# Second half of the first convolution one segment earlier, y's copies and half a store ahead of the loads of x, output stored in two halves

## The chip, the cores and the metric

The kernel runs on one core of one Trainium2 chip. The metric is the device time of a whole execution in microseconds. Before the change the median of three runs is 3998.91 us (3985.33 to 4013.44). All later times in this text are microseconds unless marked otherwise.

## The reference

The input x is (32, 16, 256, 256) in fp32: 32 images, 16 channels. Two layers follow each other.

```python
# layer 0
y   = conv3x3_same(x, conv_w)                     # 16 -> 16 channels, no bias
h   = relu(einsum('bchw,kc->bkhw', y, w1) + b1)   # 16 -> 128 (hidden)
x1  = x + einsum('bkhw,ck->bchw', h, w2) + b2     # 128 -> 16
# layer 1
c1  = relu(conv3x3_same(x1, w1_) + b1_)
out = conv3x3_same(c1, w2_) + b2_ + x1
```

All of it is fp32. The kernel takes the first mix (16 to 128) in two parts: y and the weights are each written as a rounded high part (fp32r) and a low part, and `mix1_hi` and `mix1_lo` are both multiplied with a tile that holds y's high part on 16 partitions of each group of 32 and y's low part on the other 16.

## The kernel before

**Tiling.** The rows of all images are laid end to end in 4 stripes and cut into 129 blocks (`BLOCKS`) of 8 rows per stripe. One tile is 128 partitions by 4 x 512 fp32 (1 MB). The engines all run the same loop, `rounds(step)`, of 129 + 4 rounds, each on its own queue, held together by semaphores. In round n a block is at a different stage for each kind of work: the first convolution works on block n, the update that gives x1 on blocks n-1 and n-2, the second convolution on n-2, the third on n-3 and n-4.

**TensorE.** A round has eight segments, each followed by one `hidden` step of the first mix. Segment 1 is the update's second half of block n-2, segment 2 the first half of the first convolution (`conv0_`, half 0), segment 3 half 1 of the third convolution of block n-4 (`conv2_`), segment 4 half 1 of `conv0_`, segment 5 the update's first half of block n-1, segment 6 `conv1_` half 0, segment 7 `conv2_` half 0 of block n-3, segment 8 `conv1_` half 1. A convolution segment is 48 matmuls, an update segment 32, a hidden step 16 (8 each of ya or yb, alternating). The hidden step after segment 8 is the first that reads block n's y, and it waits until all eight copies of y's low part have landed (`y_copied`). A segment writes one of four pairs of PSUM banks, `seg_pair(i)`, and the hidden step behind it writes the pairs of this segment's two predecessors; `emptied` and `before_segment` hold the waits for that.

**ScalarE and VectorE.** After each half of `conv0_` ScalarE rounds PSUM into ya (`high`, L377) and copies ya to yb (`high_b`, L381); VectorE subtracts ya from PSUM into `y_low` (`low`, L427). Both evacuate one half of each hidden step (L372, L422). VectorE also makes x1 (`add_update`, L434) and the output (`add_x1`, L442).

**SyncE (SP) issues every DMA**, in this order in round n: four that turn x1 of block n-2 (256 KB each), the load `xr` of block n (1 MB), half 0 of x for block n+1 (1 MB, once `conv0_` half 0 is done), the store of block n-4 (1 MB, once both halves of the output are made), half 1 of x for block n+1 (1 MB, once `conv0_` half 1 is done), the eight copies of `y_low` into ya and yb (128 KB each, `copy_low`, L152 and L153, once `low` and `high_b` of half 1 are done), and four that turn c1 of block n-2 (256 KB each, after segment 8). x has one buffer per half, ya and yb two each, the output one, x1 three, so a store, a load or a copy that is late holds up its reader. GpSimd adds a bias to `xr` (L205).

Of the kernel before, what the change touches and what calls it, by code (L numbers as in the profile page):

```python
# [7 lines left out]
SIDE = 2  # L8
COLS = SIDE * W
P = 128  # L10
# [17 lines left out]
def exists(n):  # L28
    return 0 <= n < BLOCKS
# [18 lines left out]
def build_program(nc, xs, xr, conv0_w, conv1_w, conv2_w, mix1_w, mix2_w, mix1_b, x1_b, c1_b, out_b,  # L48
# [3 lines left out]
    with ExitStack() as ctx:  # L52
# [44 lines left out]
        xr_loaded = [sem(f"xr_loaded{i}") for i in range(2)]  # L97
        stored = sem("stored")
        cleared = sem("cleared")
# [37 lines left out]
        def _(sp):  # L137
# [7 lines left out]

            def store(n):
                sp.dma_start(out[bass.ds(n * P, P), :], out_sb[:].rearrange("p s w -> p (s w)")).then_inc(stored, 16)

# [12 lines left out]
            def step(n):  # L161
                if exists(n - 2):
                    sp.wait_ge(x1_ready, 4 * (n - 2) + 4)
                    turn(x1_sb[(n - 2) % X1_RING], x1_turned[n % 2], x1_turned[(n + 1) % 2], x1_copied)
                    if exists(n):
                        load_xr(n)
                if exists(n + 1):
                    sp.wait_ge(conv0_done, 2 * n + 1)
                    load_x(n + 1, 0)
                if exists(n - 4):  # L170
                    sp.wait_ge(out_ready, 2 * (n - 4) + 2)
                    store(n - 4)
                if exists(n):
                    if exists(n + 1):
                        sp.wait_ge(conv0_done, 2 * n + 2)
                        load_x(n + 1, 1)
                    sp.wait_ge(y_lo, 2 * n + 2)
                    sp.wait_ge(y_hi_b, 2 * n + 2)
                    copy_low(n)
                if exists(n - 2):  # L180
                    sp.wait_ge(c1_ready, 2 * (n - 2) + 2)
                    turn(c1_sb[n % 2], c1_turned[n % 2], c1_turned[(n + 1) % 2], c1_copied)
# [10 lines left out]
            rounds(step)  # L193
            sp.wait_ge(stored, 16 * BLOCKS)

# [17 lines left out]
        def _(pe):  # L213
# [50 lines left out]
            def emptied(n, i):  # L264

                if i < 1:
                    n, i = n - 1, i + 8
                if i == 1 and exists(n - 2):
                    pe.wait_ge(x1_ready, 4 * (n - 2) + 4)
                if i == 2 and exists(n):  # L270
                    pe.wait_ge(y_hi, 2 * n + 1)
                    pe.wait_ge(y_lo, 2 * n + 1)
                if i == 3 and exists(n - 4):
                    pe.wait_ge(out_ready, 2 * (n - 4) + 2)
                if i == 4 and exists(n):
                    pe.wait_ge(y_hi, 2 * n + 2)
                    pe.wait_ge(y_lo, 2 * n + 2)
                if i == 5 and exists(n - 1):
                    pe.wait_ge(x1_ready, 4 * (n - 1) + 2)
                if i == 6 and exists(n - 2):  # L280
                    pe.wait_ge(c1_ready, 2 * (n - 2) + 1)
                if i == 7 and exists(n - 3):
                    pe.wait_ge(out_ready, 2 * (n - 3) + 1)
                if i == 8 and exists(n - 2):
                    pe.wait_ge(c1_ready, 2 * (n - 2) + 2)
# [30 lines left out]
            def step(n):  # L316
# [5 lines left out]
                if exists(n):  # L322
                    before_segment(n, 2)
                    pe.wait_ge(x_loaded[0], 16 * n + 16)
                    conv0_(0, seg_pair(2))
                hidden(n, 2)
                if exists(n - 4):
                    before_segment(n, 3)
                    if exists(n - 3):
                        pe.wait_ge(c1_copied, TURN * (n - 2))  # L330
                    conv2_(n - 4, 1, seg_pair(3))
                hidden(n, 3)
                if exists(n):
                    before_segment(n, 4)
                    pe.wait_ge(x_loaded[1], 16 * n + 16)
                    conv0_(1, seg_pair(4))
                hidden(n, 4)
# [28 lines left out]
        def _(act):  # L366
# [22 lines left out]
            def step(n):  # L389
# [4 lines left out]
                if exists(n):  # L394
                    high_b(n, 0)
                relu_hidden(n, 3)
                if exists(n):
                    high(n, 1, seg_pair(4))
                relu_hidden(n, 4)
                if exists(n):  # L400
                    high_b(n, 1)
                relu_hidden(n, 5)
# [13 lines left out]
        def _(dve):  # L416
# [13 lines left out]
            def add_update(n, j, pair):  # L430
                q, k = j // 2, j % 2
                dve.wait_ge(upd_done, STRIPES * n + j + 1)
                dve.wait_ge(xb_ready, 2 * n + k + 1)
# [4 lines left out]
            def add_x1(n, k, pair):  # L438
                dve.wait_ge(conv2_done, 2 * n + k + 1)
                if k == 0 and exists(n - 1):  # L440
                    dve.wait_ge(stored, 16 * n)
                nc.vector.scalar_tensor_tensor(out_sb[:, 2 * k:2 * k + 2, :], banks[:, 2 * pair:2 * pair + 2, :],  # L442
# [3 lines left out]
            def step(n):  # L446
# [4 lines left out]
                if exists(n):  # L451
                    low(n, 0, seg_pair(2))
                relu_hidden(n, 2)
                if exists(n - 4):
                    add_x1(n - 4, 1, seg_pair(3))
                relu_hidden(n, 3)
                if exists(n):
                    low(n, 1, seg_pair(4))
                relu_hidden(n, 4)
# [106 lines left out]
```

## Time and profile before

| | |
|---|---|
| median of the runs | 3998.91 us (3985.33 to 4013.44, 3 runs) |
| the profiled execution's own time | 3986.92 us |
| its span | 3985.1 us |
| mean granted clock of TensorE | 0.988 of 2.4 GHz |
| busy share TensorE, VectorE, ScalarE, GpSimd | 95%, 57%, 48%, 19% |
| moved by DMA | 955.13 MB, 240 GB/s |

The span is from the first to the last instruction; the profiled execution's time is 1.8 us more than its span and 12 us under the median. Busy shares are of the span. An engine can be 95% busy and still not be at work at its own pace, because the ends of matmuls are modelled, so the start times of equal steps are the better measure.

### The profile page before, as it was taken

To read this page: it belongs to the slowest core of one execution; us is meant where nothing else is said; L and a number is where in the kernel's file an instruction comes from. 1 tells how busy PE (TensorE), PEld (TensorE's weight loads), DVE (VectorE), ACT (ScalarE), POOL (GpSimd) and SP (SyncE) were. 2 spreads that over 40 slices of the span, in tenths; PEclk is the share of its full clock that TensorE was granted. 3 is DMA by queue.
4 is the path that set the end of the run, shared out by engine and by line. 5 is a ranking of instruction groups with operands and counts; after the bars stand their busy time and mean duration, and the time that the engine had idled before them with its cause. 6 is when DMAs were issued, how large, how long until landed. Compare 5 with 4: busy or idle time off the path is not lost.

```text
span 3985.1 us, 117066 instructions
## 1 busy us (share of the span) xinstructions
PE 3771.0 (95%) x53664; PEld 1178.9 (30%) x53664; DVE 2270.9 (57%) x2068; ACT 1899.2 (48%) x1807; POOL 737.9 (19%) x266
## 2 busy tenths in 40 slices
PE   6999999999999999999999999999999999999997
PEld 1323233323333232232322233322323233223332
DVE  3555555555565565555555555655555555555553
ACT  3444444444455454444444444444444444444542
POOL 2211121121121121112111211211112112111210
PEclk8999999999999999999999999999999999999998
DMA  6888887888888888888888888888878788888874
GB/s 189 250 235 236 241 258 232 246 251 244 240 257 246 241 261 238 236 241 253 239 239 240 249 238 244 254 239 239 241 235 253 232 242 248 243 234 248 260 240 137
DMA packets 175446, 955.13 MB, mean 240 GB/s; under 512 B 42224, under 2 KB 42864, under 8 KB 75888
## 3 DMA queue, kind: packets, MB, share of 16 engines
q1 hardware_dynamic: 174960, 947.64, 79.9%
q8 instruction: 428, 7.01, 0.8%
q14 instruction: 58, 0.48, 0.0%
HBM read 406.41 MB, written 135.27 MB: 136 GB/s over the span
## 4 chain that ended last, share of the span: by engine, by line
PE 52%; DMA 23%; SPq 14%; ACT 9%; issue 1%; DVE 0%
PE banks L220 30%; DMA yb<-y_low 21%; PE banks L259 13%; PE banks L312 9%; SPq L152 7%; SPq L153 6%; ACT ya L377 3%; ACT hid L372 3%; ACT yb L381 3%; DMA c_turned<-c_sb 2%; ACT c_sb L386 0%; SPq L157 0%; SPq L158 0%; DMA x_sb<-xs 0%; DVE y_low L427 0%
## 5 line engine op out<-in xcount | busy, mean ns | idle before, releaser
L372 ACT ACTIVATE hid<-banks,mix_bias 128x1024 f32<-128x1024 f32 x1032 | 1150.7, 1115 | 1166.3 <-PE banks L312 1165.9
L422 DVE TENSOR_SCALAR hid<-banks,mix_bias 128x1024 f32<-128x1024 f32 x1032 | 1318.0, 1277 | 638.7 <-PE banks L312 638.7
L220 PE MATMUL banks<-x_sb,conv 64*32 64x510 f32 (+1 forms) x18576 | 1446.4, 594 | 9.3 <-DMA x_sb<-xs 8.0
L205 POOL TENSOR_SCALAR xr_sb<-xr_sb,x_bias_at 128x1024 f32<-128x1024 f32 x258 | 730.7, 2844 | 3161.6 <-DMA xr_sb<-xr 3161.6
L259 PE MATMUL banks<-hid,mix 128*32 128x512 f32 x8256 | 959.7, 606 | 0.0
L220 PE MATMUL banks<-c_sb,conv 64*32 64x510 f32 (+1 forms) x6192 | 727.0, 598 | 25.1 <-DMA c_turned<-c_sb 21.1
L220 PE MATMUL banks<-c_turned,conv 64*32 64x510 f32 (+1 forms) x6192 | 726.9, 598 | 0.0
L220 PE MATMUL banks<-x_turned,conv 64*32 64x510 f32 (+1 forms) x6192 | 718.6, 592 | 0.0
L427 DVE TENSOR_TENSOR y_low<-banks,ya 128x1024 fp32r<-128x1024 f32 x258 | 316.0, 1225 | 588.1 <-ACT ya L377 588.1
L434 DVE SCALAR_TENSOR_TENSOR x_sb<-banks,x_keep,xr_sb 128x512 f32<-128x512 f32 x516 | 386.3, 749 | 234.9 <-PE banks L259 224.5
L220 PEld LDWEIGHTS banks<-x_sb,conv 64*32 64x32 f32 x18576 | 394.7, 106 | 391.9 <-issue 343.1
L386 ACT ACTIVATE c_sb<-banks,c_bias_at 128x1024 f32<-128x1024 f32 x258 | 287.4, 1114 | 446.5 <-PE banks L220 446.5
L442 DVE SCALAR_TENSOR_TENSOR out_sb<-banks,out_bias,x_sb 128x1024 f32<-128x1024 f32 x258 | 331.4, 1284 | 238.9 <-PE banks L220 230.9
L377 ACT CAST ya<-banks 128x1024 fp32r<-128x1024 f32 x258 | 261.2, 1013 | 432.7 <-PE banks L220 432.6
L312 PE MATMUL banks<-ya,mix_hi 32*128 32x512 f32 x2064 | 261.9, 497 | 164.5 <-DMA yb<-y_low 160.5
L259 PEld LDWEIGHTS banks<-hid,mix 128*32 128x32 f32 x8256 | 245.4, 111 | 576.1 <-issue 542.2
L220 PEld LDWEIGHTS banks<-c_sb,conv 64*32 64x32 f32 x6192 | 191.2, 107 | 410.3 <-issue 410.3
L220 PEld LDWEIGHTS banks<-x_turned,conv 64*32 64x32 f32 x6192 | 188.2, 106 | 379.4 <-issue 379.4
L312 PEld LDWEIGHTS banks<-ya,mix_hi 32*128 32x128 f32 x2064 | 99.0, 182 | 602.4 <-issue 343.1
L312 PE MATMUL banks<-yb,mix_hi 32*128 32x512 f32 x2064 | 261.1, 496 | 9.5 <-DVE y_low L427 5.4
L381 ACT CAST yb<-ya 128x1024 fp32r<-128x1024 f32 x258 | 269.8, 1046 | 0.1
L312 PEld LDWEIGHTS banks<-yb,mix_hi 32*128 32x128 f32 x2064 | 98.8, 181 | 439.5 <-issue 435.9
(16 smaller groups left out, 816.7 us busy)
## 6 DMA issues: line engine op xcount, KB each, us to landing
x_sb<-xs SPq DMA_DIRECT2D x258, 1024.0 KB, 11.2
xr_sb<-xr SPq DMA_DIRECT2D x129, 1024.0 KB, 7.8
x_turned<-x_sb SPq DMA_DIRECT2D x516, 256.0 KB, 4.0
c_turned<-c_sb SPq DMA_DIRECT2D x516, 256.0 KB, 4.0
out<-out_sb SPq DMA_DIRECT2D x129, 1024.0 KB, 9.3
ya<-y_low SPq DMA_DIRECT2D x516, 128.0 KB, 6.7
yb<-y_low SPq DMA_DIRECT2D x516, 128.0 KB, 7.1
conv<-conv_w SPq DMA_DIRECT2D x2, 96.0 KB, 3.1
```

Source lines behind the costliest of these rows:

```text
L205: nc.gpsimd.tensor_scalar(xr_sb[n % 2][:, k::2, :], xr_sb[n % 2][:, k::2, :], x1_bias_at[:, 2 * n + k:2 * n + k + 1], None, ALU.add).then_ ...
L220: return nc.tensor.matmul(to[:, :, w], weights[rows, tap, :], src[:, :, r], start=(step == 0), stop=(step == 2))
L259: last = nc.tensor.matmul(bank(pair, j % 2, c), mix2[:, row, :], hid[(8 * n + 2 * j + row) % HID_RING][:, c, :], start=(row == 0), stop=(r ...
L312: last = nc.tensor.matmul(banks[:, 2 * ((pair + 1 + c // 2) % 4) + c % 2, :], weights[rows, :], tile[rows, j, :], start=(weights is mix1_h ...
L372: nc.scalar.activation(hid[m % HID_RING][:, 0:2, :], banks[:, 2 * pair:2 * pair + 2, :], ACT.Relu, bias=mix1_bias[:, 0:1]).then_inc(relu_a ...
L377: nc.scalar.copy(ya[n % 2][:, 2 * q:2 * q + 2, :], banks[:, 2 * pair:2 * pair + 2, :]).then_inc(y_hi, 1)
L381: nc.scalar.copy(yb[n % 2][:, 2 * q:2 * q + 2, :], ya[n % 2][:, 2 * q:2 * q + 2, :].bitcast(f32)).then_inc(y_hi_b, 1)
L386: nc.scalar.activation(c1_sb[n % 2][:, 2 * k:2 * k + 2, :], banks[:, 2 * pair:2 * pair + 2, :], ACT.Relu, bias=c1_bias_at[:, bass.ds(2 * n ...
L422: nc.vector.tensor_scalar(hid[m % HID_RING][:, 2:4, :], banks[:, 2 * pair:2 * pair + 2, :], mix1_bias[:, 0:1], 0.0, ALU.add, ALU.max).then ...
L427: nc.vector.tensor_tensor(y_low[:, 2 * q:2 * q + 2, :], banks[:, 2 * pair:2 * pair + 2, :], ya[n % 2][:, 2 * q:2 * q + 2, :].bitcast(f32), ...
L434: nc.vector.scalar_tensor_tensor(x1_sb[n % X1_RING][:, 2 * k + q, :], banks[:, 2 * pair + k, :], x1_keep[:, bass.ds(2 * n + k, 1)], xr_sb[ ...
L442: nc.vector.scalar_tensor_tensor(out_sb[:, 2 * k:2 * k + 2, :], banks[:, 2 * pair:2 * pair + 2, :], out_bias[:, 0:1], x1_sb[n % X1_RING][: ...
```

## The change

`conv0_` half 1 goes from segment 4 to segment 3 and `conv2_` half 1 of block n-4 from 3 to 4, with `high`, `high_b`, `low`, `add_x1` and the waits in `emptied` moved along. On SP the eight copies of y now stand right behind the load of `xr`; behind them half 1 of the store of block n-4, then both halves of x for block n+1, then half 0 of the store of block n-3, then the turns of c1. Each half of a store is 512 KB, has a semaphore of its own, and lands in an output tensor that is laid out in halves. `add_update` gets one more wait, on `out_ready` of the block whose x1 buffer it writes again.

```diff
--- before.py
+++ after.py
@@ -95,7 +95,7 @@
         weights_loaded = sem("weights_loaded")
         x_loaded = [sem(f"x_loaded{q}") for q in range(2)]
         xr_loaded = [sem(f"xr_loaded{i}") for i in range(2)]
-        stored = sem("stored")
+        stored = [sem(f"stored{k}") for k in range(2)]
         cleared = sem("cleared")
         mix1_split = sem("mix1_split")
         tables_ready = sem("tables_ready")
@@ -143,8 +143,9 @@
                 sp.dma_start(xr_sb[n % 2][:].rearrange("p s w -> p (s w)"), xr[bass.ds(n * P, P), :]
                              ).then_inc(xr_loaded[n % 2], 16)
 
-            def store(n):
-                sp.dma_start(out[bass.ds(n * P, P), :], out_sb[:].rearrange("p s w -> p (s w)")).then_inc(stored, 16)
+            def store(n, k):
+                sp.dma_start(out[bass.ds((2 * n + k) * P, P), :],
+                             out_sb[:, 2 * k:2 * k + 2, :].rearrange("p s w -> p (s w)")).then_inc(stored[k], 16)
 
             def copy_low(n):
                 for c in range(4):
@@ -164,19 +165,20 @@
                     turn(x1_sb[(n - 2) % X1_RING], x1_turned[n % 2], x1_turned[(n + 1) % 2], x1_copied)
                     if exists(n):
                         load_xr(n)
-                if exists(n + 1):
-                    sp.wait_ge(conv0_done, 2 * n + 1)
-                    load_x(n + 1, 0)
-                if exists(n - 4):
-                    sp.wait_ge(out_ready, 2 * (n - 4) + 2)
-                    store(n - 4)
-                if exists(n):
-                    if exists(n + 1):
-                        sp.wait_ge(conv0_done, 2 * n + 2)
-                        load_x(n + 1, 1)
+                if exists(n):
                     sp.wait_ge(y_lo, 2 * n + 2)
                     sp.wait_ge(y_hi_b, 2 * n + 2)
                     copy_low(n)
+                if exists(n - 4):
+                    sp.wait_ge(out_ready, 2 * (n - 4) + 2)
+                    store(n - 4, 1)
+                if exists(n + 1):
+                    sp.wait_ge(conv0_done, 2 * n + 2)
+                    for q in range(2):
+                        load_x(n + 1, q)
+                if exists(n - 3):
+                    sp.wait_ge(out_ready, 2 * (n - 3) + 1)
+                    store(n - 3, 0)
                 if exists(n - 2):
                     sp.wait_ge(c1_ready, 2 * (n - 2) + 2)
                     turn(c1_sb[n % 2], c1_turned[n % 2], c1_turned[(n + 1) % 2], c1_copied)
@@ -191,7 +193,8 @@
             for n in range(2):
                 load_xr(n)
             rounds(step)
-            sp.wait_ge(stored, 16 * BLOCKS)
+            for k in range(2):
+                sp.wait_ge(stored[k], 16 * BLOCKS)
 
         @block.gpsimd
         def _(pool):
@@ -270,11 +273,11 @@
                 if i == 2 and exists(n):
                     pe.wait_ge(y_hi, 2 * n + 1)
                     pe.wait_ge(y_lo, 2 * n + 1)
-                if i == 3 and exists(n - 4):
-                    pe.wait_ge(out_ready, 2 * (n - 4) + 2)
-                if i == 4 and exists(n):
+                if i == 3 and exists(n):
                     pe.wait_ge(y_hi, 2 * n + 2)
                     pe.wait_ge(y_lo, 2 * n + 2)
+                if i == 4 and exists(n - 4):
+                    pe.wait_ge(out_ready, 2 * (n - 4) + 2)
                 if i == 5 and exists(n - 1):
                     pe.wait_ge(x1_ready, 4 * (n - 1) + 2)
                 if i == 6 and exists(n - 2):
@@ -324,16 +327,16 @@
                     pe.wait_ge(x_loaded[0], 16 * n + 16)
                     conv0_(0, seg_pair(2))
                 hidden(n, 2)
+                if exists(n):
+                    before_segment(n, 3)
+                    pe.wait_ge(x_loaded[1], 16 * n + 16)
+                    conv0_(1, seg_pair(3))
+                hidden(n, 3)
                 if exists(n - 4):
-                    before_segment(n, 3)
+                    before_segment(n, 4)
                     if exists(n - 3):
                         pe.wait_ge(c1_copied, TURN * (n - 2))
-                    conv2_(n - 4, 1, seg_pair(3))
-                hidden(n, 3)
-                if exists(n):
-                    before_segment(n, 4)
-                    pe.wait_ge(x_loaded[1], 16 * n + 16)
-                    conv0_(1, seg_pair(4))
+                    conv2_(n - 4, 1, seg_pair(4))
                 hidden(n, 4)
                 if exists(n - 1):
                     before_segment(n, 5)
@@ -393,12 +396,12 @@
                 relu_hidden(n, 2)
                 if exists(n):
                     high_b(n, 0)
+                if exists(n):
+                    high(n, 1, seg_pair(3))
                 relu_hidden(n, 3)
                 if exists(n):
-                    high(n, 1, seg_pair(4))
+                    high_b(n, 1)
                 relu_hidden(n, 4)
-                if exists(n):
-                    high_b(n, 1)
                 relu_hidden(n, 5)
                 if exists(n - 2):
                     relu_c1(n - 2, 0, seg_pair(6))
@@ -429,6 +432,8 @@
 
             def add_update(n, j, pair):
                 q, k = j // 2, j % 2
+                if j == 0 and exists(n - X1_RING):
+                    dve.wait_ge(out_ready, 2 * (n - X1_RING) + 2)
                 dve.wait_ge(upd_done, STRIPES * n + j + 1)
                 dve.wait_ge(xb_ready, 2 * n + k + 1)
                 nc.vector.scalar_tensor_tensor(x1_sb[n % X1_RING][:, 2 * k + q, :], banks[:, 2 * pair + k, :],
@@ -437,8 +442,8 @@
 
             def add_x1(n, k, pair):
                 dve.wait_ge(conv2_done, 2 * n + k + 1)
-                if k == 0 and exists(n - 1):
-                    dve.wait_ge(stored, 16 * n)
+                if exists(n - 1):
+                    dve.wait_ge(stored[k], 16 * n)
                 nc.vector.scalar_tensor_tensor(out_sb[:, 2 * k:2 * k + 2, :], banks[:, 2 * pair:2 * pair + 2, :],
                                                out_bias[:, 0:1], x1_sb[n % X1_RING][:, 2 * k:2 * k + 2, :],
                                                ALU.add, ALU.add).then_inc(out_ready, 1)
@@ -451,11 +456,11 @@
                 if exists(n):
                     low(n, 0, seg_pair(2))
                 relu_hidden(n, 2)
+                if exists(n):
+                    low(n, 1, seg_pair(3))
+                relu_hidden(n, 3)
                 if exists(n - 4):
-                    add_x1(n - 4, 1, seg_pair(3))
-                relu_hidden(n, 3)
-                if exists(n):
-                    low(n, 1, seg_pair(4))
+                    add_x1(n - 4, 1, seg_pair(4))
                 relu_hidden(n, 4)
                 if exists(n - 1):
                     add_update(n - 1, 0, seg_pair(5))
@@ -556,10 +561,10 @@
     for name, a in arrays.items():
         arrays[name] = a = np.ascontiguousarray(a)
         args[name] = nc.dram_tensor(name, a.shape, mybir.dt.from_np(a.dtype), kind="ExternalInput").ap()
-    out = nc.dram_tensor("out", (BLOCKS * P, STRIPES * COLS), mybir.dt.float32, kind="ExternalOutput").ap()
+    out = nc.dram_tensor("out", (2 * BLOCKS * P, 2 * COLS), mybir.dt.float32, kind="ExternalOutput").ap()
     build_program(nc, out=out, **args)
     r = run_bass_kernel_spmd(nc, [arrays], core_ids=[0])
-    got = np.asarray(r.results[0]["out"]).reshape(BLOCKS, 2, 2, 2, CH, 2, 2, SIDE, W)
-    got = np.stack((got[:, 0], got[:, 1, ::-1]), 1)
-    got = got.transpose(6, 1, 0, 5, 2, 3, 7, 4, 8).reshape(STRIPES * PER_STRIPE, PITCH, SIDE, CH, W)[:, :H]
+    got = np.asarray(r.results[0]["out"]).reshape(BLOCKS, 2, 2, 2, 2, CH, 2, SIDE, W)
+    got = np.stack((got[:, :, 0], got[:, :, 1, ::-1]), 2)
+    got = got.transpose(6, 2, 0, 1, 3, 4, 7, 5, 8).reshape(STRIPES * PER_STRIPE, PITCH, SIDE, CH, W)[:, :H]
     return np.ascontiguousarray(got.transpose(0, 2, 3, 1, 4)).reshape(IMAGES, CH, H, W)
```

## Rows read from the trace of the kernel before

**Rows 1.** Page: the chain that ended last, by line.

```profile
PE banks L220 30%; DMA yb<-y_low 21%; PE banks L259 13%; PE banks L312 9%; SPq L152 7%; SPq L153 6%; ACT ya L377 3%; ACT hid L372 3%; ACT yb L381 3%; DMA c_turned<-c_sb 2%; ACT c_sb L386 0%; SPq L157 0%; SPq L158 0%; DMA x_sb<-xs 0%; DVE y_low L427 0%
```

**Rows 2.** Waits: engine, line, releaser: us in total, times, longest us.

```profile
PE banks L312 <- DMA yb<-y_low: 160.5, 119, 13.5
PE banks L220 <- DMA c_turned<-c_sb: 21.1, 11, 7.3
DVE out_sb L442 <- DMA out<-out_sb: 8.0, 2, 4.0
```

**Rows 3.** TensorE in order of time, one round: start, us, line, count, idle before.

```profile
2022.85 0.51 PE L312 MATMUL banks<-ya,mix_hi 32*128 32x512 f32 x4 [2.18 <-DMA yb<-y_low]
...
2027.08 0.51 PE L312 MATMUL banks<-yb,mix_hi 32*128 32x512 f32 x4
...
2027.75 2.80 PE L220 MATMUL banks<-x_sb,conv 64*32 64x512 f32 x48
2030.48 0.50 PE L312 MATMUL banks<-ya,mix_hi 32*128 32x512 f32 x4
...
2033.88 0.51 PE L312 MATMUL banks<-yb,mix_hi 32*128 32x512 f32 x4
...
2037.28 0.50 PE L312 MATMUL banks<-ya,mix_hi 32*128 32x512 f32 x4
...
2037.95 3.64 PE L259 MATMUL banks<-hid,mix 128*32 128x512 f32 x32
```

**Rows 4.** Line 312 of the whole trace: ns min/median/max, first and last start.

```profile
L312 PE MATMUL banks<-ya,mix_hi x2064: 463/496/792, 29.7 to 3927.9; 32*128 32x512 f32 x188
L312 PE MATMUL banks<-yb,mix_hi x2064: 464/496/791, 32.1 to 3931.3; 32*128 32x512 f32 x188
```

**Rows 5.** Two stretches, at and behind a long wait; PEclk is third from the end.

```profile
1533.80:1536.80 3.00, 0.14 (x8) 0.00 (x0) 0.00 (x0) 1.11 (x1) 0.00 (x0) 1.00 0.37 90
1537.80:1541.20 3.40, 3.40 (x20) 0.87 (x16) 1.30 (x2) 1.00 (x1) 0.00 (x0) 0.50 0.69 219
```

**Rows 6.** Chain in order of time, the round of rows 3: start, us, what.

```profile
2040.49 0.54 SPq L152
...
2045.58 8.41 DMA yb<-y_low
```

**Rows 7.** SP in order of time, the same round: start, us of the issue.

```profile
2029.96 1.13 SPq L159 DMA_DIRECT2D x_turned<-x_sb  x1
2031.13 0.59 SPq L143 DMA_DIRECT2D xr_sb<-xr  x1
2031.77 0.59 SPq L139 DMA_DIRECT2D x_sb<-xs  x1
2035.37 0.34 SPq L147 DMA_DIRECT2D out<-out_sb  x1
2037.45 0.33 SPq L139 DMA_DIRECT2D x_sb<-xs  x1
...
2054.96 1.18 SPq L159 DMA_DIRECT2D c_turned<-c_sb  x1
```

**Rows 8.** Issue to landing of yb<-y_low (L153), x_sb<-xs (L139), xr_sb<-xr (L143), c_turned (tile).

```profile
DMA to landing us min/median/max: 3.6/7.1/9.5
DMA to landing us min/median/max: 4.8/11.2/14.7
DMA to landing us min/median/max: 5.6/7.8/11.0
DMA to landing us min/median/max: 3.2/4.0/6.9
```

**Rows 9.** VectorE in order of time, the same round.

```profile
2032.85 1.27 DVE L422 TENSOR_SCALAR hid<-banks,mix_bias 128x1024 f32<-128x1024 f32 x1
```

**Rows 10.** Page: the DMA queue of the kernel, share of 16 engines last.

```profile
q1 hardware_dynamic: 174960, 947.64, 79.9%
```

**Rows 11.** Chain in order of time, head.

```profile
23.58 5.98 DMA yb<-y_low
```

## The prediction, made before the change was run

> **What bounds the kernel now.** I read the chain of waits first. A quarter to a third of it is one loop between TensorE and the copies of y: the copies' flight, 21%, and their issue on SP, 7% and 6% [rows 1]. The list of waits then says what TensorE itself lost: 160.5 us in 119 waits for the last copy of y, the longest 13.5 us, which is the one at the start [rows 2]. So 147.0 us lie in the body, a little over 1.1 us a round. Third, TensorE in order of time gives its own pace [rows 3]: from the hidden step at 2022.85 to the one at 2027.08, over an update segment, 4.23; from 2027.08 to 2030.48, to 2033.88, to 2037.28, over convolution segments, 3.40 each. A round has two of the first kind and six of the second, so without waits it would take 2 x 4.24 + 6 x 3.40 = 28.88. Fourth, the line of the hidden steps in the whole trace [rows 4]: the first of 1032 starts at 29.7, the last at 3931.3. At its own pace the 1031 steps between are 128 rounds and seven steps, 128 x 28.88 + 25.48 = 3722.1; measured are 3901.6. **179.5 us** are above the pace, 1.40 a round.
>
> 147.0 of these are the waits for y. The other 32.5 have two sources. Waits for the turned c1 are at most 21.1, and their longest, 7.3, lies in the tail behind the last hidden step, so 14 or less [rows 2]. And TensorE's clock: in the 3.00 us in which it stands waiting for y from 1533.80 on it is busy 0.14, and in the 3.40 us from 1537.80 on, soon behind the wait, the granted clock is 0.50, 1.2 GHz in place of 2.4 [rows 5]. Such a stretch costs 3.40 x 0.5 = 1.7 us of work. A longer wait for y is thus paid twice. If the waits go, the slow stretches behind them have no cause left.
>
> **The change part by part.** All times are those of the round in rows 3, in which the next hidden step that needs the copies would fall at 2022.85 + 28.88 = 2051.73.
>
> *The swap of segments 3 and 4.* Half 1 of the first convolution ends at 2033.88 in place of 2037.28, 3.40 earlier. Its rounding, subtraction and second cast follow at the same distance, because half 0 shows the same pattern behind segment 2. The number of matmuls is unchanged: 0 us on TensorE. The first copy was issued at 2040.49 and the last at 2045.58 [rows 6]; they become 2037.09 and 2042.18. The load of xr and the turns of x1, the last thing on SP ahead of them, are out at 2031.7 [rows 7], so SP is free.
>
> *The copies ahead of the loads of x.* Before, 4 MB were issued between 2031.13 and 2037.8 in front of the copies (xr, two halves of x, the store), on top of the 1 MB of turns just before [rows 7], and the last copy took 8.41 us to land [rows 6]. Now only the turns and xr are in front; xr's median landing of 7.8 [rows 8] puts it at 2038.9. The bounds of the last copy's flight are 3.6 (the shortest) and 9.5 (the longest, with the full queue) [rows 8]. At 3.6 it lands at 2045.8, at 9.5 at 2051.7, which is the due time itself. I take 4, near the lower end, since the queue ahead is 3 MB shorter, and land at 2046: **5.5 us early**, and even with the old 8.41 it would be 1.1 us early. The wait of 147.0 goes to 0, and with it the slow clock stretches.
>
> *What is late next.* The loads of x are now issued behind eight copies and half a store, at about 2042.8 + 0.4 = 2043.2 and 2043.8. They are due at segment 2 and 3 of the next round, 2027.75 + 28.88 = 2056.63 and 3.40 later [rows 3], 13.4 and 16.2 us after issue. Their flight was 4.8 to 14.7, median 11.2, in a queue that held the turns and xr, and the first half the store too [rows 8]; now most ahead of them has landed. I take 9, so 4 us early, at 0. Their cover is those 13.4 us; at 14.7 every time it would cost 1.3 a round. The turns of c1 keep their issue point, behind segment 8 (last issue 2054.96 [rows 7], while the copies landed at 2053.99 [rows 6], so 0.9 behind the hidden step). In a round without waits the engine no longer stands still behind segment 8 and the issue comes about 3 us behind the hidden step, at 2054.9. Their reader, half 1 of the third convolution, moves one segment later, to 2033.88 + 0.67 + 28.88 = 2063.43, against a flight of 3.2 to 6.9 [rows 8], so 2058 to 2062: in time by 1.6 even at the longest. Half a store (512 KB) is now in front of them. The x1 turns and xr have the same place and a shorter queue.
>
> *PSUM and VectorE.* The hidden relu on VectorE behind half 0 starts 2.37 behind that segment's end (2032.85 against 2030.48) and ends 3.64 behind [rows 3, 9]; behind half 1 it would end at 2033.88 + 3.64 = 2037.52, and segment 5, which needs that bank, starts at 2037.95 [rows 3]. The cover is 0.43, the same as segment 4 had before (2034.12 against 2034.55), and there it sufficed. `add_x1` follows with a whole update segment of room. The new wait of `add_update` on `out_ready` stands behind `add_x1` and a relu on the same engine, so it is met when it is reached: 0. Were the 0.43 gone, each tenth of a microsecond lost would be 13 us in all.
>
> *The store in halves.* One more issue of 0.34 [rows 7] on SP a round, which waits for `low` and for c1 anyhow, and one wait more for half 0's output in segment 7, at which the turns of c1 are not ready anyhow. 0 us. In the tail VectorE twice waited 4.0 for the whole store before it wrote the other half [rows 2]; these go, but they are largely beside TensorE's work: I take -1, bounds 0 and -8.
>
> A rule speaks against halving: the Trainium skill, DMA: Bandwidth & Descriptors, Rules for kernel authors, wants 1 MiB and more in a DMA for full bandwidth, and the page's part on the anatomy of one DMA gives a fixed cost of about 2.0 us each. By that the sum would be 129 x 2.0 = 258 us higher if each extra store stood on the path. The sum above goes by the queue: no wait for a store is in the body's list [rows 2], the turns, a quarter of the size, land in 4.0 [rows 8], and I keep 0.
>
> *Head.* The first copies landed 5.98 after the last issue at 23.58 [rows 11], behind 2 MB of x that now come later. At best the flight is 3.6 [rows 8], 2.4 less. But these loads are needed for block 1 soon after and start 10 us later: bounds -5 to +4, I take -2.
>
> **Sum.** 3986.9 (the profiled execution) - 179.5 - 2 - 1 + 4 for small waits and a few slow stretches that stay (of the 32.5 I give back an eighth) = **3808 us**. The bounds: all terms at their best, 3986.9 - 179.5 - 5 - 8 = 3794; leftovers of 0.3 a round, 3846. The profiled execution is 12.0 under the median of the runs; the spread of those (28 us) fits waits whose length differs. A kernel at TensorE's pace has less of that, so I expect runs near 3808 too, 191 under the median.
>
> **The rivals.**
>
> *Part of the wait stays or moves.* The copies land late in some rounds, or c1's turns do behind the half store. For it: the longest flights just meet the due times. Against it: the waits for c1's turns were 11 in 129 rounds, before they had 3.40 more. At half a microsecond a round, 3808 + 64 = 3872. Chance 0.10.
>
> *The DMA engines become the bound.* They work 0.799 x 3985.1 / 129 = 24.7 us a block [rows 10], 85% of a round of 28.88. If shorter rounds make packets slower, so that the work comes to 30.0, the time is 3808 + 128 x 1.1 = 3949. The 4.2 us to spare speak against it. With the page's 2.0 us for the extra store it would be 26.7, still under 28.88. Chance 0.03.
>
> *Slower: x comes late.* SP issues x 6 to 11 us later than before. The place is segment 2, in front of everything else on TensorE. If the flight is over 13.4, each microsecond over costs 128. At 15.4, 0.7 above the longest seen, the wait is 2.0 a round: 3808 + 256 = **4064**, and more with the clock behind it. It cancels the gain at a flight of 14.8 (1.4 a round) and is over 1% slower from about 15.2. For it: the longest flight of 14.7. Against: the median, and the shorter queue ahead. Chance 0.05; another 0.03 for a flight between 14.6 and 15.2, which ends within 1%.
>
> **How the numbers follow.** Forecast 0.79, partial 0.10, DMA bound 0.03, no change 0.03, slower 0.05. The first three are faster by over 1% of the median (40 us, about what a measurement of this kernel can tell from no change): 0.92. The range runs from 3794 to 3850, which holds the forecast and the lower half of the partial case.
>
> **What would show it.** Right: steps of 3.40 and 4.24 and rounds of 28.9 throughout, no wait of line 312 for yb in the body, the last copy issued 3.4 us earlier against segment 2 and landing in 4 to 5, a granted clock of 1.00 between head and tail. Wrong: a wait of line 220 for x_sb in segment 2 or 3 (the slower rival), one for c_turned in segment 4 (the partial one), a VectorE relu as releaser of segment 5 (the 0.43), or rounds that are still 30 with copies that land in time, which would mean that the pace and not the wait was misread.

## The result: 3793.7 us, and the profile after

| | before | after |
|---|---|---|
| median of the runs | 4005.07 us (4 runs) | 3793.66 us (3791.56 to 3797.19, 4 runs) |
| the profiled execution and its span | 3986.92, 3985.1 | 3792.67, 3790.8 |
| mean granted clock of TensorE | 0.988 | 0.995 |

The ratio is **0.948 (0.9441 to 0.9518)**, so the change saves 5.2%. 3808 was forecast; the measured median lies 0.3 us under the low end of the range, 3794. The mechanism was right, the size of three terms was not. One execution each of two experiments, e10_order_and_halves (7478.10) and d5_copies_late (5330.23), ran in a second, slower state and is left out of their medians below.

The page of the changed kernel, its busy shares, the granted clock in 40 slices, the DMA queue and the chain of waits:

```profile
PE 3739.1 (99%) x53664; PEld 1173.3 (31%) x53664; DVE 2281.4 (60%) x2068; ACT 1889.1 (50%) x1807; POOL 738.3 (19%) x266
...
PEclk8999999999999999999999999999999999999999
...
q1 hardware_dynamic: 193536, 947.65, 86.7%
...
PE 98%; DMA 1%; SPq 0%; ACT 0%; DVE 0%; issue 0%
PE banks L223 56%; PE banks L262 24%; PE banks L315 18%; DMA yb<-y_low 0%; DMA c_turned<-c_sb 0%; DMA x_sb<-xs 0%; SPq L154 0%; SPq L153 0%; SPq L191 0%; ACT hid L375 0%; ACT ya L380 0%; DVE y_low L430 0%; ACT c_sb L389 0%; DVE hid L425 0%; SPq L158 0%
```

Against [rows 1] the copies' flight has gone from 21% to nothing and the chain is TensorE's own work. The list of waits of the changed kernel (engine, line, releaser: us in total, times, longest) answers to [rows 2]:

```profile
PEld banks L262 <- DVE hid L425: 50.0, 129, 0.8
...
PE banks L315 <- DMA yb<-y_low: 11.9, 1, 11.9
PE banks L223 <- DMA c_turned<-c_sb: 11.6, 2, 7.3
PE banks L223 <- DMA x_sb<-xs: 8.1, 2, 6.6
...
PE banks L262 <- DVE hid L425: 1.0, 3, 0.4
```

Every wait of TensorE for a DMA that is left is in the head or the tail: one for y and two for x at the start, and two for c1's turns at the end. TensorE and SP in order of time, one round of the changed kernel:

```profile
2004.53 0.53 SPq L153 DMA_DIRECT2D ya<-y_low  x1
...
2009.09 0.59 SPq L154 DMA_DIRECT2D yb<-y_low  x1
2009.72 0.58 SPq L147 DMA_DIRECT2D out<-out_sb  x1
2010.34 2.10 SPq L139 DMA_DIRECT2D x_sb<-xs  x2
2017.24 0.34 SPq L147 DMA_DIRECT2D out<-out_sb  x1
2020.47 1.15 SPq L158 DMA_DIRECT2D c_turned<-c_sb  x2
...
2022.37 1.23 SPq L160 DMA_DIRECT2D c_turned<-c_sb  x1
```
```profile
2019.16 0.50 PE L315 MATMUL banks<-ya,mix_hi 32*128 32x512 f32 x4
...
2023.39 0.51 PE L315 MATMUL banks<-yb,mix_hi 32*128 32x512 f32 x4
...
2024.07 2.80 PE L223 MATMUL banks<-x_sb,conv 64*32 64x512 f32 x48
2026.79 0.51 PE L315 MATMUL banks<-ya,mix_hi 32*128 32x512 f32 x4
...
2027.47 2.80 PE L223 MATMUL banks<-x_sb,conv 64*32 64x512 f32 x48
2030.20 0.50 PE L315 MATMUL banks<-yb,mix_hi 32*128 32x512 f32 x4
```

The steps are 4.23 and 3.40 as in [rows 3], with no idle time at 2019.16, where the hidden step that needs the copies starts. How late each transfer may be is read from these rows and the flights (a flight is the time from issue to landing, a transfer is due when its reader would start). The issue-to-landing times of the changed kernel (yb<-y_low, x_sb<-xs, tile c_sb):

```profile
DMA to landing us min/median/max: 3.4/4.2/5.9
DMA to landing us min/median/max: 5.3/8.8/12.4
DMA to landing us min/median/max: 3.1/4.1/7.3
```

The last copy leaves at 2009.09 and is due at 2019.16: with 4.2, 5.9 us to spare. The first load leaves at 2010.34 and is due at 2024.07: with 8.8, 4.9 to spare. The last turn leaves at 2022.37 and is due in segment 4, at 2030.20 + 0.67 = 2030.87: with 4.1, 4.4 to spare, and 1.2 with the longest flight. Had its reader stayed in segment 3 (2027.47), 1.0 would be left with the median, and the longest flight would be 2.2 late. The 4.1 is the median of all four turns; that of the last turn alone is 4.8 in this trace, which leaves 3.7, or 0.3 with the reader in segment 3.

Where the 194.3 us of span went, by the first and last hidden step of the changed kernel, against [rows 4]:

```profile
L315 PE MATMUL banks<-ya,mix_hi x2064: 462/496/791, 28.2 to 3742.4; 32*128 32x512 f32 x188
L315 PE MATMUL banks<-yb,mix_hi x2064: 464/496/791, 30.7 to 3745.8; 32*128 32x512 f32 x188
```

Head: 29.7 to 28.2, -1.5. Body: 3901.6 to 3745.8 - 28.2 = 3717.6, -184.0. Tail behind the last hidden step: 53.8 to 45.0, -8.8.

### The profile page after: what moved, and what is told of

Same layout as the page of the kernel before. It is cut to its first block, busy times and chain, and to the rows that moved or that the text cites. A ratio compares the mean times of both kernels' runs of the same rounds, so it can differ in the third digit from the quotient of the medians.

```text
span 3790.8 us, 117322 instructions
## 1 busy us (share of the span) xinstructions
PE 3739.1 (99%) x53664; PEld 1173.3 (31%) x53664; DVE 2281.4 (60%) x2068; ACT 1889.1 (50%) x1807; POOL 738.3 (19%) x266
## 4 chain that ended last, share of the span: by engine, by line
PE 98%; DMA 1%; SPq 0%; ACT 0%; DVE 0%; issue 0%
PE banks L223 56%; PE banks L262 24%; PE banks L315 18%; DMA yb<-y_low 0%; DMA c_turned<-c_sb 0%; DMA x_sb<-xs 0%; SPq L154 0%; SPq L153 0%; SPq L191 0%; ACT hid L375 0%; ACT ya L380 0%; DVE y_low L430 0%; ACT c_sb L389 0%; DVE hid L425 0%; SPq L158 0%
## 5 line engine op out<-in xcount | busy, mean ns | idle before, releaser
L262 PE MATMUL banks<-hid,mix 128*32 128x512 f32 x8256 | 942.6, 597 | 1.0 <-DVE hid L425 1.0
```

What stands on the lines that cost most here:

```text
L262: last = nc.tensor.matmul(bank(pair, j % 2, c), mix2[:, row, :], hid[(8 * n + 2 * j + row) % HID_RING][:, c, :], start=(row == 0), stop=(r ...
```

## Experiments

The change has three edits: the swap of the segments (S), the copies in front of the loads of x (O), the store in halves (H). Seven runs and the kernel before make up all combinations. Each experiment was timed in 3 rounds beside the kernel before on the same chip, and its ratio is to that one (medians 4000.33 for e1 to e4, 3996.39 for e9 and e10). The rows were not all timed beside each other, so a difference of 0.2% between two of them is a hint and no more. Where the store stands goes with the edits: in e9 the swap makes the output's second half later, and the store was put behind the copies; in e2, e3 and e10 the store, or half 1 of it, stays in front of them.

| edits | run | median us | ratio to before (95%) |
|---|---|---|---|
| none | before | 4005.07 | 1 |
| H | e3_half_stores | 3892.69 | 0.9733 (0.9674 to 0.9792) |
| O | e2_copies_first | 4066.36 | 1.0172 (1.0112 to 1.0232) |
| S | e9_swap_alone | 4293.46 | 1.074 (1.0688 to 1.0793) |
| O, H | e10_order_and_halves | 4288.69 | 1.0718 (1.0667 to 1.0769) |
| S, O | e4_whole_store | 3801.19 | 0.950 (0.9452 to 0.9549) |
| S, H | e1_loads_first | 3801.59 | 0.9502 (0.9454 to 0.955) |
| S, O, H | after | 3793.66 | 0.948 (0.9441 to 0.9518) |

**Loads of x in front again.**

```diff
+                if exists(n + 1):
+                    for q in range(2):
+                        sp.wait_ge(conv0_done, 2 * n + q + 1)
+                        load_x(n + 1, q)
                 if exists(n):
                     sp.wait_ge(y_lo, 2 * n + 2)
                     ...
-                if exists(n + 1):
-                    sp.wait_ge(conv0_done, 2 * n + 2)
-                    for q in range(2):
-                        load_x(n + 1, q)
```

> The changed kernel, but both loads of x go out in front of the copies of y again (each as soon as its half of the first convolution is done); swap of segments and halved store stay. Theory S, the start of the copies decides (3.4 us earlier, against waits that averaged 1.1): the flight is again 7 to 9 us behind 4 MB, the last copy lands at most 9.5 behind its issue and just in time, so 3793 to 3805 us. Theory Q, the queue in front decides: most of the waits for y stay, 3880 to 3960.

3801.59 us, as theory S had it. The list of waits of this run has 8 waits of TensorE for y, 13.9 us of the 18.4 in the head, though the copies fly 7.2 us at the median and up to 9.9 (`yb<-y_low`, against 4.2 in the changed kernel):

```profile
PE banks L315 <- DMA yb<-y_low: 18.4, 8, 13.9
```
```profile
DMA to landing us min/median/max: 3.5/7.2/9.9
```

With the swap and the halves, the queue in front of the copies costs little; starting 3.4 us earlier is enough for y.

**Only the order on SP.**

```diff
-                if exists(n + 1):
-                    sp.wait_ge(conv0_done, 2 * n + 1)
-                    load_x(n + 1, 0)
                 if exists(n - 4):
                     sp.wait_ge(out_ready, 2 * (n - 4) + 2)
                     store(n - 4)
                 if exists(n):
-                    if exists(n + 1): ... load_x(n + 1, 1)
                     ...
                     copy_low(n)
+                if exists(n + 1):
+                    sp.wait_ge(conv0_done, 2 * n + 2)
+                    for q in range(2):
+                        load_x(n + 1, q)
```

> The kernel before with one edit: on SP the eight copies of y are issued in front of both loads of x; the whole store stays in front of them, and the segments stay where they were. Theory Q (queue): the last copy is issued 5 to 6 us ahead of its due time and lands in 4 to 5, so the waits go, 3795 to 3815, plus a few waits for x, which is now issued about 10 us ahead of its reader against a flight of 9: up to 3850. Theory S (start): without the swap the waits stay, 3950 or more.

4066.36 us: slower than before by 1.1 to 2.3%. Theory S has an open range that holds this time, but its reason, waits for y, is not the one. The wait for y in the body is gone, as theory Q said, but another has come (list of waits, then TensorE and SP in order of time, all of this run):

```profile
PE banks L218 <- DMA c_turned<-c_sb: 206.0, 111, 7.2
...
PE banks L310 <- DMA yb<-y_low: 15.5, 2, 11.9
```
```profile
2021.92 1.15 SPq L139 DMA_DIRECT2D x_sb<-xs  x2
2029.08 1.15 SPq L157 DMA_DIRECT2D c_turned<-c_sb  x2
...
2031.67 0.61 SPq L159 DMA_DIRECT2D c_turned<-c_sb  x1
```
```profile
2035.39 0.51 PE L310 MATMUL banks<-ya,mix_hi 32*128 32x512 f32 x4
...
2037.71 0.62 PE L218 MATMUL banks<-c_sb,conv 64*32 64x512 f32 x2 [1.58 <-DMA c_turned<-c_sb]
```

Both loads of x leave 7 us ahead of c1's turns, the last turn leaves at 2031.67, and segment 3 waits for it until 2037.71. The third convolution's half 1 stands in segment 3 and is due 4.4 us after that issue. Two things have changed for the last turn (medians in the traces of this run and of the kernel before): it flies 6.6 us in place of 4.0, and it leaves 3.3 us behind the hidden step in place of 2.3, because TensorE no longer stands still there for y.

**One load behind the turns.** To test that it is the load in front which delays them (against e2_copies_first):

```diff
                 if exists(n + 1):
                     sp.wait_ge(conv0_done, 2 * n + 2)
-                    for q in range(2):
-                        load_x(n + 1, q)
+                    load_x(n + 1, 0)
                 if exists(n - 2):
                     sp.wait_ge(c1_ready, 2 * (n - 2) + 2)
                     turn(c1_sb[n % 2], ...)
+                if exists(n + 1):
+                    load_x(n + 1, 1)
```

> As e2_copies_first (old segments, whole store, copies in front of the loads), but half 1 of x is loaded behind the turns of c1 in place of in front of them. Theory T: e2 is slow because 2 MB of x stand in front of c1's turns, whose reader (segment 3) comes 8.3 us behind the hidden step; with 1 MB less in front they land 2 to 3 us earlier, the wait for c_turned falls from 206 us to 0 to 60 and the time to 3800 to 3880; half 1 of x, issued 7 us ahead of its reader, may wait a little. Rival U: the wait comes from SP's issue times or from the chip's copies of 8 KB rows and stays over 150: 3980 or more.

4445.75 us, ratio 1.109 (1.1054 to 1.1126). The time was missed by far: x itself is now late in every round, up to 6.3 us. But the wait for c1's turns fell from 206.0 to 20.1, as theory T said of it, and their last turn flies 4.0 again at the median:

```profile
PE banks L219 <- DMA x_sb<-xs: 433.4, 128, 6.3
PE banks L219 <- DMA c_turned<-c_sb: 20.1, 28, 7.3
```

So x has no place behind the turns, and in front of them it makes them late unless their reader comes later.

**Only the halves.** (The store call as in the changed kernel; half 1 in the old place, half 0 in front of c1's turns.)

> The kernel before, only the store in two halves: half 1 in the old place of the store, half 0 in front of the turns of c1; each half has its own count. There is 0.5 MB less in front of the copies, about 1.6 us at 320 GB/s. If the queue in front is what makes the copies late, the waits fall from 1.1 to 0.2 or 0.3 us a round: 3820 to 3870. If halving does nothing for the copies: 3980 to 4010. If small transfers cost the queue, above 4010.

3892.69 us, 23 over the upper end. The waits of TensorE for y fell from 160.5 to 38.0 with 512 KB less in front of the copies (their median flight is 5.2 in place of 7.1), and 61.4 for c1's turns took part of their place:

```profile
PE banks L225 <- DMA c_turned<-c_sb: 61.4, 40, 7.2
...
PE banks L317 <- DMA yb<-y_low: 38.0, 33, 12.9
```

**The whole store kept.**

> The changed kernel with the store whole again, behind the copies, and one count: no half store in front of the turns of c1. If the halving carries none of the gain: 3793 to 3800. If it is needed because half 0 of the output (segment 7) waits for a store issued 6 us before: VectorE waits 0.5 to 2 us a round for it, and TensorE part of that: 3800 to 3900. The tail should show VectorE's two 4 us waits for the store again, 2 to 8 us of time.

3801.19 us. VectorE waits 300.9 us for the store (127 times, longest 4.3), nearly all of it where TensorE does not need it. The first and last hidden steps lie 3722.9 us apart, against 3717.6 in the changed kernel. The medians are 7.5 us apart, 0.2%, which two runs that were not timed beside each other do not settle.

**The swap alone.**

> The kernel before with the segments swapped and nothing else on purpose: loads of x in front of the copies, whole store with one count. (The store has to go behind the copies, since its second half is now made in segment 4.) If the swap is the part that carries the gain, by 3.4 us for the copies and 3.4 us for c1's turns: 3800 to 3830, VectorE waiting for the whole store as in e4_whole_store and TensorE hardly. If it needs one of the other two: 3850 or more.

Far slower, 4293.46 us. This was the largest surprise. The list of waits and VectorE and TensorE in order of time of this run:

```profile
DVE out_sb L442 <- DMA out<-out_sb: 735.9, 127, 8.1
...
PE banks L257 <- DVE hid L420: 45.7, 116, 0.4
```
```profile
2014.11 1.28 DVE L442 SCALAR_TENSOR_TENSOR out_sb<-banks,out_bias,x_sb 128x1024 f32<-128x1024 f32 x1 [4.95 <-DMA out<-out_sb]
2015.31 2.47 DVE L420 TENSOR_SCALAR hid<-banks,mix_bias 128x1024 f32<-128x1024 f32 x2
```
```profile
2015.49 0.51 PE L310 MATMUL banks<-ya,mix_hi 32*128 32x512 f32 x4 [1.54 <-issue]
...
2016.64 5.34 PE L257 MATMUL banks<-hid,mix 128*32 128x512 f32 x32 [0.41 <-DVE hid L420]
```

The swap makes the output's half 1 one segment later, and in this run the store stands behind the copies and both loads. It flies 9.6 us (median; 6.4 in e4), and half 0 of the next output, in segment 7, may not overwrite its buffer before. VectorE stands 5.8 us a round with two relus queued behind the wait. TensorE waits above all for the output itself, whose PSUM banks the next hidden step writes: the idle time of 1.54 that the row calls "issue" ends at 2015.49, 0.10 behind VectorE's output step (2014.11 + 1.28). 121 of the 125 idle times of this kind, 300.2 us in all, end 0.10 behind that step; the relus cost 45.7 more, and 79 stretches of 3.4 us at 1.2 GHz about 135. Either other edit removes this: halves let half 0 go by its own count, and the copies in front of the loads let the store go ahead of 2 MB.

**Order and halves without the swap.**

> All of the change but the swap: copies in front of the loads, store in halves, old segments. If c1's turns behind 2 MB of x against a reader in segment 3 are what makes e2_copies_first slow, half a store more in front of them makes it no better: 4050 to 4130, wait for c_turned 200 us or more. If the halves repair it as they repaired part of the kernel before: 3850 to 3950.

4288.69 us. The direction was right and the size short: the wait for c1's turns is 349.9 us in 122 waits, against 206.0 with the whole store in front of the copies. Both loads of x and half a store are in front of the turns here, and the last turn flies 7.6 us at the median.

**The slower rival's place, tried.** Loads of x behind half 0 of the store in the changed kernel:

```diff
-                if exists(n + 1): ... load_x(n + 1, q)
                 if exists(n - 3):
                     sp.wait_ge(out_ready, 2 * (n - 3) + 1)
                     store(n - 3, 0)
+                if exists(n + 1): ... load_x(n + 1, q)
```

> The changed kernel with both loads of x behind half 0 of the store, so they are issued 7 us later, 6.5 and 9.3 us ahead of their readers. This is the slower rival of the prediction made real: at the flight of 8.8 (median after) TensorE waits 2 us a round in segment 2, 4040 to 4080 with slow clock stretches; at a flight of 5.3 to 6 (an empty queue ahead) no wait for x, and c1's turns behind the 2 MB decide: 3795 to 3850.

4143.53 us, ratio 1.0334 (1.0298 to 1.037). It waits in both places named, 115.2 us for x and 181.1 for c1's turns, whose flight is 8.7 in place of 4.1; only one of the two was expected at a time. The flight of x is shorter than in the changed kernel (7.6 against 8.8), so it is late here by its issue and not, as in the rival, by its flight.

**Everything behind the copies 4.5 us later.**

```diff
                     sp.wait_ge(y_hi_b, 2 * n + 2)
+                    if exists(n - 1):
+                        sp.wait_ge(upd_done, STRIPES * (n - 1) + 2)
                     copy_low(n)
```

> The changed kernel, SP waits for both updates of segment 5 before it issues the copies: copies, half store and loads of x all go 4.5 us later. The copies then land at their issue plus 4, 1.5 to 2 us ahead of the hidden step: no wait for yb. Half 0 of x is issued 9 us ahead of its reader against a flight of 8.8, and c1's turns are behind more of x. If the margins are as I read them (6.5 for y, 5 for x, 2 for c1's turns): 3795 to 3830, waits for c_turned or x_sb under 30 us. If the margins are smaller: over 3850.

4098.15 us, ratio 1.0259 (1.0202 to 1.0317); the margins had been read too wide. y itself held, but c1's turns did not (list of waits, landing of tile c_sb), and the waits for x grew a little, to 33.8 in place of 8.1:

```profile
PE banks L225 <- DMA c_turned<-c_sb: 232.0, 126, 7.2
...
PE banks L317 <- DMA yb<-y_low: 16.9, 3, 11.9
```
```profile
DMA to landing us min/median/max: 3.2/8.2/13.5
```

The margin of the turns is not a fixed distance from their issue: it includes what is still queued in front, and 4.5 us less time for 2 MB of x to drain took 4.1 us from it at the median.

**The same delay with the loads in front.**

> As e1_loads_first, with the copies held back 4.5 us by the same wait on segment 5. They are behind 3 to 4 MB and so late: with a flight of 5 to 8 TensorE waits 0.5 to 3 us a round for yb. If a long wait is paid twice (the granted clock falls behind waits of 2 us and over), the time above the pace is more than the waits: 3900 to 4100, and at least 15 stretches at half clock in the body. If waits are paid once: time = 3793 plus the sum of the waits.

3801.77 us, and no loss against e1_loads_first. I expected late copies; they flew 4.2. The loads in front had time to drain: at the median the second of them lands 1.6 us behind the issue of the first copy here, and 9.2 behind it in e1_loads_first. The sum of the waits for y in the body stayed at 7.4 us, so this run says nothing on whether a wait is paid twice.

**Two queues in the tail.** ScalarE issues two of c1's four turns in the last rounds (four DMAs in all).

> The changed kernel; in the last four rounds two of the four turns of c1 are issued by ScalarE and not by SP, so the last of them goes out 1.2 us earlier, twice on the chain. 3789 to 3792 if the tail's waits of 4.3 and 7.3 us are issue as much as flight; 3793 to 3796 if the flight is what counts.

3795.88 us (3794.42 to 3796.86): no gain against the changed kernel. The two waits became 4.71 and 7.46 in place of 4.31 and 7.29, so issue is not what they consist of.

## Why the prediction was right, and where its sizes were off

- **What bounds the kernel: right.** The body fell from 3901.6 to 3717.6. I had 3722.1 for the pace, because I gave all 128 rounds 28.88 and the last seven steps 25.48; the first three rounds take 84.9 in place of 86.6, and the last seven steps 22.7. That is 4.5 us of the 15 by which the profiled execution was missed.
- **Waits for y to 0, and the slow clock with them: right.** In the trace's clock records 13 stretches of 3.4 us of the body before (behind the first 75 us) were at 1.2 GHz, none after. In the runs with a long wait in most rounds there are 25 (e2), 79 (e9) and 117 (e5, mean clock 0.947). e2 shows what this adds: from its first to its last hidden step, 29.0 to 4007.0, are 3978.0, 260 over the changed kernel, of which the waits for c1's turns are about 194 and the slow stretches (99 us at half the clock) about 50. "A longer wait is paid twice" was too strong, though: of the 28 waits of 1.87 us and more in the body before, 13 had a slow stretch behind them and 15 had none, among these one of 2.80 and the one of 2.18 in rows 3. The 4 us that I kept for leftovers did not exist: 127 of the 128 steps in front of the hidden step that needs the copies took 3.40, and the first one 2.01.
- **The swap, "0 us on TensorE": right for TensorE, too small in what it is for.** I costed it by the copies' 3.4 us and gave c1's turns one sentence, "in time by 1.6 even at the longest". The runs turn this around. Without the swap the same order is slower than before by 1.7%, with the halves by 7.2%, because the turns of c1 come late. The extra segment for their reader is what makes the new order possible. I had put late turns as a rival that still gains (3872); without the swap they cost more than the change gains (4288.69 against 3793.66). That the turns were in time in the changed kernel was in part luck: I took their flight from a queue in which the loads of x were issued in front of the copies, and left out the 2 MB that are now between the copies and the turns. With the loads 6.7 us later (x7) or everything 4.5 us later (d5) the last turn flies over 10 us at the median.
- **The copies ahead of the loads: the flight was right** (4 forecast, 4.2 measured), but with the swap and the halves the edit brings at most 7.9 us (3801.59 to 3793.66, not timed beside each other).
- **The store in halves, "0 us": right beside the other two** (7.5 us at most), wrong as a statement about the edit: alone it saves 2.7%, and with the swap alone it separates 3801.59 from 4293.46. The rule of the Trainium skill (DMA: Bandwidth & Descriptors, Rules for kernel authors), 1 MiB and more in a DMA, did not bear out as a price of this edit: DMA work a block rose from 24.7 to 0.867 x 3790.8 / 129 = 25.5 us in the changed kernel, but most of that does not come from the halves. With the halves alone (e3) it is 0.819 x 3889.4 / 129 = 24.7, as before, and with the store whole in the changed kernel (e4) 0.855 x 3801.9 / 129 = 25.2. The 2.0 us that I named from the same page of the Trainium skill stand there for a DMA issued by GpSimd; here SP issues them all, and no run shows such a cost for the extra store.
- **The relu's cover of 0.43: right.** The weight load waits 50.0 us in all for it at segment 5, TensorE 1.0.
- **Tail: the term that was most off.** -1 was taken, bounds 0 and -8; it was -8.8. This term is half of the 15 us. In the tail before TensorE stood idle twice (chain in order of time):

```profile
3962.89 5.35 PE banks L220 x48
3968.24 1.49 issue
3969.73 2.80 PE banks L220 x48
3972.54 2.47 issue
3975.01 4.50 PE banks L220 x48
```

  Both end 0.10 behind an output step of VectorE (3968.35 + 1.28 and 3973.63 + 1.28). By `seg_pair`, segments 3 and 7 share a pair of PSUM banks, so there each half of the third convolution waits until the half before it is evacuated; segments 4 and 7 do not share one. The five traces without the swap (before, e2, e3, e5, e10) all have these two waits, the eight with it have none. So the swap took away these 4.0 us; the whole store is only in 1.0 of them (the second wait is 2.48 in e2 and 1.48 in e3, with the halves). I saw the 4.0 us waits of VectorE and took them to lie beside TensorE's work, and missed the shared banks. The rest: TensorE's busy time behind the last hidden step fell from 32.52 to 28.89, at a granted clock of 0.89 in place of 0.78, which is 3.6, and the last store, half as large, is awaited 2.3 in place of 3.5 at the end, which is 1.2.
- **The slower rival: right in its place, its price not tested.** x7_loads_late costs 350 us over the changed kernel (4143.53), but by a later issue of x and not by a longer flight, and more of its waits are for the turns behind the loads (181.1) than for x (115.2).

Open: why some waits of 2 us have a slow stretch behind them and others none, and so how much of the tail's clock follows from its waits (in e4, without the two waits, it is 0.80 and the tail 49.2 us long). Nor was c1's reader moved without moving the convolution.

## What to carry to other kernels

Edits to one queue of DMAs, issued in order by one engine, are not additive: each of these alone or in pairs gives a ratio anywhere from 0.950 to 1.074. Reading the due time of every transfer behind the moved one, and not of the moved one alone, would have named the turns of c1 and the store's buffer, which cost the time in those above 1. For a transfer, write down issue, flight and due time together with the bytes still queued in front; a margin that was read with an emptying queue shrinks when something in front is delayed. Where a reader can be moved later at no cost on its own engine, that buys room for all that is queued ahead of its data. And where two segments share PSUM banks, look at the tail, where nothing stands between them any more.

## What was not expected of the hardware

The flight of the same 128 KB copies was 4.2 us with the loads of x behind them and 7.2 with these 2 MB in front, but holding them back 4.5 us brought 4.2 again and cost nothing. In the body before, each of the 13 slow stretches (3.4 us at 1.2 GHz) began 0.2 to 1.4 us behind a wait of TensorE of 1.87 to 2.95 us, 12 of them for y and one, of 1.94, for c1's turns. But 15 other waits of 1.90 to 2.80 us had none behind them, and neither had the 81 waits from 0.5 to 1.85 us, so the length of the wait alone does not tell.
